# AdaLN transformer block on 8 cores: denser weight-mean units in the V projection, and K and Q norms interleaved by chunk

## The edit

Mean units are emitted at every second V tile and not at every fourth. K and Q norms are emitted in turn by chunk, with a square tile and a PSUM tile of their own for Q. The root and negation of the K maximum are done per chunk. The waits are on the tokens of the chunk before, and the wait of the Q matmuls for the stores has moved to the scaling that rewrites the stored tile.

```diff
-            if t % 4 == 0:
+            if t % 2 == 0:
                 emit_mean_unit()
...
+    g_sqq, sqq = alloc("sqq", [128, T], BF16, "right")
...
+          nc.psum_tensor("npsq", [128, T], F32) as npqt):
...
-        for c in range(NDC):
+        def emit_knorm(c):
...
-            p.wait(S, "S", eT)
+            if c >= 1:
+                p.wait(S, "S", eT, kmm_tok[c - 1])
             p.wait(S, "S", eS)
             p.inc(S.activation(sqb, Kc[:, c * T:(c + 1) * T], AF.Square), eS)
             tok_sq = p.cnt[eS]
             p.wait(TE, "T", eS, tok_sq)
-            p.wait(TE, "T", eV)
+            if c >= 1:
+                p.wait(TE, "T", eV, kmax_tok[c - 1])
...
             p.inc(V.reduce_max(Nk[:, c:c + 1], nps, axis=AXX), eV)
-        tok_nk = p.cnt[eV]
-        p.wait(S, "S", eV, tok_nk)
-        p.wait(S, "S", eS)
-        p.inc(S.activation(Nq, Nk, AF.Sqrt), eS)
-        tok_sn = p.cnt[eS]
-        p.wait(V, "V", eS, tok_sn)
-        p.wait(V, "V", eV)
-        p.inc(V.tensor_scalar(Nq, Nq, -1.0, None, ALU.mult), eV)
-        tok_negk = p.cnt[eV]
-        for c in range(NDC):
-            p.wait(S, "S", eV, tok_negk)
-            p.wait(S, "S", eT)
+            kmax_tok[c] = p.cnt[eV]
+            p.wait(S, "S", eV, kmax_tok[c])
             p.wait(S, "S", eS)
-            p.inc(S.activation(sqb, Qc[:, c * T:(c + 1) * T], AF.Square), eS)
+            p.inc(S.activation(Nq[:, c:c + 1], Nk[:, c:c + 1], AF.Sqrt), eS)
+            tok_sn = p.cnt[eS]
+            p.wait(V, "V", eS, tok_sn)
+            p.wait(V, "V", eV)
+            p.inc(V.tensor_scalar(Nq[:, c:c + 1], Nq[:, c:c + 1], -1.0,
+                                  None, ALU.mult), eV)
+            negk_tok[c] = p.cnt[eV]
+
+        def emit_qnorm(c):
+            p.wait(S, "S", eV, negk_tok[c])
+            if c >= 1:
+                p.wait(S, "S", eT, qmm_tok[c - 1])
+            p.wait(S, "S", eS)
+            p.inc(S.activation(sqq, Qc[:, c * T:(c + 1) * T], AF.Square), eS)
             tok_sq = p.cnt[eS]
             p.wait(TE, "T", eS, tok_sq)
-            p.wait(TE, "T", eS)
-            p.wait(TE, "T", "dc8", p.cnt.get("dc8", 0))
+            if c >= 1:
+                p.wait(TE, "T", eS)
...
-                p.inc(TE.matmul(nps[:, sl], bdiag, sqb[:, sl],
+                p.inc(TE.matmul(npsq[:, sl], bdiag, sqq[:, sl],
                                 start=True, stop=True), eT)
-            tok_nmm = p.cnt[eT]
+            qmm_tok[c] = p.cnt[eT]
             for par in range(2):
...
-                p.wait(S, "S", eT, tok_nmm)
+                p.wait(S, "S", eT, qmm_tok[c])
+                if c >= 1:
+                    p.wait(S, "S", eV, c8v_tok[c - 1])
                 p.wait(S, "S", eS)
-                p.inc(S.activation(qnr[rsl, :], nps[rsl, :], AF.Sqrt), eS)
+                p.inc(S.activation(qnr[rsl, :], npsq[rsl, :], AF.Sqrt), eS)
                 tok_qn = p.cnt[eS]
                 p.wait(V, "V", eS, tok_qn)
+                if c >= 1:
+                    p.wait(V, "V", "dc8", c8d_tok[c - 1])
                 p.wait(V, "V", eV)
...
                 p.dma(Y, "Y", "dc8", C8h[hh:hh + 1, :], c8s[rsl, :])
+            c8v_tok[c] = p.cnt[eV]
+            c8d_tok[c] = p.cnt["dc8"]
+
+        for c in range(NDC):
+            emit_knorm(c)
+            if c >= 1:
+                emit_qnorm(c - 1)
+        emit_qnorm(NDC - 1)
```

More of the change, by code:

```diff
@@ L559, in _build_nc_inner @@
     g_sqb, sqb = alloc("sqb", [128, T], BF16, "right")
+    g_sqq, sqq = alloc("sqq", [128, T], BF16, "right")
     g_qnr, qnr = alloc("qnr", [128, T], F32, "right")
     g_c8s, c8s = alloc("c8s", [128, T], BF16, "right")
-    with nc.psum_tensor("nps", [128, T], F32) as npt:
+    with (nc.psum_tensor("nps", [128, T], F32) as npt,
+          nc.psum_tensor("npsq", [128, T], F32) as npqt):
         nps = npt[:]
-        for c in range(NDC):
+        npsq = npqt[:]
+        kmax_tok = {}
+        kmm_tok = {}
+        qmm_tok = {}
+        negk_tok = {}
+        c8v_tok = {}
+        c8d_tok = {}
+        def emit_knorm(c):
             p.wait(S, "S", eV, tok_mstat)
@@ L577, in _build_nc_inner @@
                                 start=True, stop=True), eT)
-            tok_nmm = p.cnt[eT]
-            p.wait(V, "V", eT, tok_nmm)
+            kmm_tok[c] = p.cnt[eT]
+            p.wait(V, "V", eT, kmm_tok[c])
             p.wait(V, "V", eV)
             p.inc(V.reduce_max(Nk[:, c:c + 1], nps, axis=AXX), eV)
-        tok_nk = p.cnt[eV]
-        p.wait(S, "S", eV, tok_nk)
-        p.wait(S, "S", eS)
-        p.inc(S.activation(Nq, Nk, AF.Sqrt), eS)
-        tok_sn = p.cnt[eS]
-        p.wait(V, "V", eS, tok_sn)
-        p.wait(V, "V", eV)
-        p.inc(V.tensor_scalar(Nq, Nq, -1.0, None, ALU.mult), eV)
-        tok_negk = p.cnt[eV]
-        for c in range(NDC):
-            p.wait(S, "S", eV, tok_negk)
-            p.wait(S, "S", eT)
-            p.wait(S, "S", eS)
-            p.inc(S.activation(sqb, Qc[:, c * T:(c + 1) * T], AF.Square), eS)
+            kmax_tok[c] = p.cnt[eV]
+            p.wait(S, "S", eV, kmax_tok[c])
+            p.wait(S, "S", eS)
+            p.inc(S.activation(Nq[:, c:c + 1], Nk[:, c:c + 1], AF.Sqrt), eS)
[11 more added lines that the diff above has]
+            p.inc(S.activation(sqq, Qc[:, c * T:(c + 1) * T], AF.Square), eS)
             tok_sq = p.cnt[eS]
             p.wait(TE, "T", eS, tok_sq)
-            p.wait(TE, "T", eS)
-            p.wait(TE, "T", "dc8", p.cnt.get("dc8", 0))
+            if c >= 1:
+                p.wait(TE, "T", eS)
             for gq in range(4):
                 sl = slice(gq * 512, (gq + 1) * 512)
-                p.inc(TE.matmul(nps[:, sl], bdiag, sqb[:, sl],
+                p.inc(TE.matmul(npsq[:, sl], bdiag, sqq[:, sl],
                                 start=True, stop=True), eT)
-            tok_nmm = p.cnt[eT]
+            qmm_tok[c] = p.cnt[eT]
             for par in range(2):
@@ L625, in _build_nc_inner @@
         return nc
-    for g in [g_c8s, g_qnr, g_sqb, g_wc1, g_wc0]:
+    for g in [g_c8s, g_qnr, g_sqq, g_sqb, g_wc1, g_wc0]:
         g.__exit__(None, None, None)
```

## What the kernel has to compute

```python
mod = (_silu(L0_c) @ L0_wmod).reshape(L0_c.shape[0], 6, 1, -1)
sa, ca, ga, sb, cb, gb = (mod[:, 0], mod[:, 1], mod[:, 2], mod[:, 3], mod[:, 4], mod[:, 5])
...
h = _layernorm(x, axis=-1) * (1 + ca) + sa
x = x + ga * _L0_attn_ref(h, L0_attn_W_qkv)     # 16 heads of 64, softmax over 2048 keys
h = _layernorm(x, axis=-1) * (1 + cb) + sb
x = x + gb * _L0_ffn_ref(h, L0_ffn_w_gate, L0_ffn_w_up, L0_ffn_w_down)
...
def _weight_quant(w):
    scale = 1.0 / jnp.clip(jnp.mean(jnp.abs(w)), 1e-05)
    wq = jnp.clip(jnp.round(w * scale), -1.0, 1.0) / scale
```

## Where the time went without the edit

| what | us |
|---|---|
| kernel, median of 2 runs (3733.67 to 3742.77) | 3738.22 |
| the profiled execution, its own time | 3748.59 |
| its span on the slowest core (cores: 3709.3 to 3747.1) | 3747.1 |
| PE busy (TensorE matmul) | 2742.3 (73%) |
| DVE busy (VectorE) | 1644.8 (44%) |
| ACT busy (ScalarE) | 1124.0 (30%) |
| V projection, from its first matmul to the last evacuation but those behind it | about 438.6 to 500.2 |
| rest of the mean units and the statistics | 500.2 to 528.9 |
| stage of norms | 528.9 to about 638 |

### Profiler output for the unedited kernel

How to read it: one execution, slowest core, us unless ns; L and a number is a source line. 1 busy time by engine, 2 the same in 40 slices (tenths; PEclk the granted TensorE clock), 3 DMA queues, 4 the chain that set the end, 5 groups by cost and what they waited for, 6 DMA issues and landing times.

```text
span 3747.1 us, 30011 instructions; the slowest of 8 cores (3709.3 to 3747.1 us)
## 1 busy us (share of the span) xinstructions
PE 2742.3 (73%) x8156; PEld 758.7 (20%) x8156; DVE 1644.8 (44%) x2446; ACT 1124.0 (30%) x1207; POOL 381.3 (10%) x701
## 2 busy tenths in 40 slices
PE   7536743999999999999999997121857857856856
PEld 1112310211111111111111111010312312312322
DVE  0365453323333333424343333568463464464454
ACT  0120015323333333424333332234341242242232
POOL 0000000101111111101111010000200200200210
PEclk9758865666666666676666666555967967967977
DMA  6449721112111111111111113322414314314323
GB/s 210 156 151 245 188 105 28 45 35 51 51 44 38 46 51 51 51 26 51 51 51 45 35 47 115 129 90 70 129 51 135 124 57 135 118 62 132 114 69 110
DMA packets 192774, 327.38 MB, mean 87 GB/s; under 512 B 135985, under 2 KB 136242, under 8 KB 178274
## 3 DMA queue, kind: packets, MB, share of 16 engines
q0 software_dynamic: 62352, 165.72, 15.5%
q1 hardware_dynamic: 130258, 159.75, 13.6%
HBM read 289.68 MB, written 42.01 MB: 89 GB/s over the span
## 4 chain that ended last, share of the span: by engine, by line
PE 56%; DVE 21%; DMA 11%; ACT 6%; issue 4%; DVEq 1%; POOL 0%; ACTq 0%; SPq 0%; POOLq 0%
PE sps L750 13%; PE sps L743 13%; PE avps L787 5%; PE dops L791 5%; PE dps L1404 4%; PE gps L1226 3%; DMA tu<-ternu 3%; PE avps L783 3%; DVE gq L1336 3%; DVE vq L1363 2%; PE ups L1230 2%; PE bcps L809 2%; DMA td<-ternd 2%; PE modps L215 2%; DMA wc<-wqkvT 2%
## 5 line engine op out<-in xcount | busy, mean ns | idle before, releaser
L759 ACT ACTIVATE PT<-sps 128x1024 bf16<-128x1024 f32 x512 | 524.3, 1024 | 515.9 <-PE sps L750 515.7
L816 DVE RECIPROCAL bcsb<-bcps 128x512 bf16<-128x512 f32 x64 | 214.9, 3358 | 944.9 <-PE bcps L809 924.7
L743 PE MATMUL sps<-c,onesb 1*128 1x512 bf16 x1024 | 515.5, 603 | 9.6 <-DMA c<-C8h 8.6
L750 PE MATMUL sps<-Qc,Kc 64*128 64x512 bf16 x1024 | 519.0, 608 | 0.0
L1226 PE MATMUL gps<-hA,tg 128*128 128x512 bf16 x1024 | 254.3, 391 | 192.9 <-DVE hA L1116 98.4
L787 PE MATMUL avps<-PT,Vc 128*64 128x512 bf16 x512 | 233.0, 455 | 22.8 <-ACT PT L759 22.8
L1349 PE MATMUL dps<-gq,td 128*128 128x512 bf16 x256 | 129.5, 608 | 161.6 <-DVE gq L1336 161.6
L1230 PE MATMUL ups<-hA,tu 128*128 128x512 bf16 x1024 | 247.7, 386 | 0.0
L791 PE MATMUL dops<-PT,onecb 128*1 128x512 bf16 x512 | 216.5, 423 | 0.0
L1248 ACT ACTIVATE sgb<-gpb 128x512 f32<-128x512 f32 x128 | 80.6, 629 | 446.5 <-DVE gpb L1240 446.5
L1404 PE MATMUL dps<-gq,td 128*128 128x512 bf16 x768 | 175.2, 391 | 34.8 <-DMA td<-ternd 34.8
(11 more groups left out here) (173 smaller groups left out, 2839.0 us busy)
## 6 DMA issues: line engine op xcount, KB each, us to landing
tg<-terng POOLq DMA_DIRECT2D x128, 256.0 KB, 3.0
tu<-ternu POOLq DMA_DIRECT2D x128, 256.0 KB, 3.1
td<-ternd POOLq DMA_DIRECT2D x32, 1024.0 KB, 7.1
wmb<-wmod SPq DMA_DIRECT2D x8, 2048.0 KB, 8.6
xs<-xT SPq DMA_DIRECT2D x16, 1024.0 KB, 5.1
mb<-wgT SPq DMA_DIRECT2D x8, 2048.0 KB, 11.5
mb<-wuT SPq DMA_DIRECT2D x8, 2048.0 KB, 11.7
mb<-wdT SPq DMA_DIRECT2D x8, 2048.0 KB, 9.1
```

The costliest lines, as they stand in the source:

```text
L743: p.inc(TE.matmul(sps[sp][:, n2 * 512:(n2 + 1) * 512], onesb[0:1, :], cb[0:1, cs:cs + 512], start=True, stop=False), eT)
L750: p.inc(TE.matmul(sps[sp][:, n2 * 512:(n2 + 1) * 512], lhsT, Qc[bp:bp + 64, q0:q0 + 512], start=False, stop=True, tile_position=(bp, 0)), eT)
L759: p.inc(S.activation(PT[hb][:, kt * 1024:(kt + 1) * 1024], sps[sp], AF.Exp, scale=0.125), eS)
L816: p.inc(V.reciprocal(bcsb, bcps[:]), eV)
```

## Expected

Chains of waits between engines, with no engine full, were taken to set the time in the changed stretch. 21 us saved on the mean units less 12 lost in the norms gave 9 net, about 3729 us, range 3714 to 3744.

## Measured

About level: a run takes 0.27% less time than it did.

| | us |
|---|---|
| kernel before, median of 29 runs | 3742.77 |
| kernel after, median of 30 runs | 3731.53 |
| ratio of after to before, with its 95% interval | 0.9973 (0.9961 to 0.9984) |
| the profiled execution of after, its own time | 3731.2 |
| its span on the slowest core (cores: 3691.6 to 3729.7) | 3729.7 |

The change made the kernel about 10 us faster: 0.27% of 3742.77 us, with an interval from 6 to 15 us. The forecast was 9. Ratios leave out executions in which the cores of one die took longer at a lower granted clock, so they are not exactly quotients of the medians.

What follows compares the result with a forecast made beforehand.

Steps and rivals of the forecast that it cites:

- The mean units: V projection and its tail: all eight FFN-weight absolute-sum reductions beside V, about 7.5 us per unit, about 21 us less.
- The rival of longer loads: V projection: loads stretch to about 15 us, units cost nearly 10, tail shrinks only 7; about 3743 us; no separate chance.
- The norms: K and Q norms after the V projection: 14.9 us per chunk against 13.6, about 121 us in all, 12 us more.
- the interleaving hides nothing and exposes the K square: Norms on ScalarE, in program order: K part 6.9 us plus Q part 7.9 per chunk, gaining only the store wait.
- What came later: Attention and FFN, behind the norms: should only shift, with no size given.

## Looking back

### Why the prediction was right

**The main cause.** Moving the last four mean units from behind the V projection to beside it gives back 22 us, and the new order of the norms takes 12 of them. From the first V matmul to the norms the cores took 90.2 us before and 68.3 after; the stage of norms took 109.1 before and 121.1 after. Each part was run by itself. With the mean units alone the kernel took 3712.78 us, 0.9934 (0.9910 to 0.9958) of the kernel before, which took 3739.18 us in that series. With the norms alone it took 3747.07, 1.0020 (0.9999 to 1.0041), with a norms stage of 121.2 us. The whole change is 0.9973 (0.9961 to 0.9984). The two parts added give 0.9954, 7 us below that, which their intervals cover.

**The mean units: forecast 21 us less, measured 21.9.** The first to the last V matmul took 60.0 us before and 60.5 after, as a mean of the cores, and the rest up to the norms 30.2 and 7.8. So four reductions left the tail and cost the projection next to nothing. The estimate took a load (10.5 us) and a reduction (4.4) as a loop over two buffers, 7.5 us per unit, close to two V tiles at 3.6 us each, 7.2. In the trace of after the reductions start 7.2 to 8.6 us apart. Both paths being so close, the number didn't depend on which of them set the pace, and the runs show that it was mostly not the loop: only on one core, where the loads took 8.8 to 11.6 us, does the chain of waits go through load after load, and its projection took 63.0 us; on the other seven it took 59.6 to 60.6, and their chain goes mostly through V tiles, evacuations and reductions (on core 2 a reduction starts at 433.40 us and the next but one at 447.86: 7.2 us per unit). That the forecast hit this step owes something to the closeness of the two. Per pair of tiles VectorE works 6.9 us (4.4 for the reduction, two evacuations of 1.2), and TensorE 7.2.

**The rival of longer loads: only a little of it.** The danger named was that two loads always in flight on all cores would stretch each to about 15 us and the kernel end at 3743. Six loads are issued behind the first V matmul. On the profiled core of before the first four took 7.7 to 7.9 us and the last two, in the tail, 10.3 and 10.5; on that of after all six took 8.8 to 11.6. Over all cores the first four had a median of 8.0 us before and 9.1 after, all six one of 8.8 both times. So the denser loads took about 1 us longer, and the longest, 11.6 us, stayed well below 15.

**The norms: forecast 12 us more, measured 12.0.** The forecast said 14.9 us per chunk and 121 for the stage; the trace has 14.92 and 121.1. The K part grew and the Q part shrank. Before, the K pass took 38.7 us (528.94 to 567.68 on the profiled core) and the Q pass 70.2. After, eight K parts take 55.4 us (6.93 each) and the Q parts with the last scaling the rest of 121.1, which is 65.7. So K costs 16.7 us more and Q 4.5 less, since the Q matmuls no longer wait for the stores (8.0 us per chunk and not 8.7).

**What in the new order costs.** The prediction said that "the interleaving hides nothing and exposes the K square". The first half was right as a description and too wide as a cause. What costs is one 0.2 us root. Before, there was one for all chunks, behind the K pass, so the next K square ran beside the maximum of the chunk before:

```profile
533.12 1.91 ACT L570 ACTIVATE sqb<-Kc 128x2048 bf16<-128x2048 bf16 x1 [2.27 <-PE nps L576]
533.14 2.29 DVE L581 TENSOR_REDUCE Nk<-nps 128x1 f32<-128x2048 f32 x1 [4.41 <-PE nps L576]
```

After, each chunk has its own, issued ahead of the Q square. It must wait for the maximum, and whatever stands behind it on ScalarE waits too: 37.8 us of idle time in eight chunks. Two runs show it. With the root issued behind the Q part, all else the same, the period fell from 14.92 to 10.30 us and the stage from 121.1 to 90.2. With the interleaving undone and the root left in each K chunk, the stage stayed at 121.7 us. So the interleaving itself doesn't cost: with the late root it makes the stage 19 us shorter than the two passes of before.

The Q square's data had been ready since the projection, and in both orders it starts only when the instruction ahead of it on ScalarE is done, at 525.40 us behind the root and, with the root moved, at 508.08 behind the K square. That fits what the Trainium skill says in "PSUM — Partial Sum Buffer", section "Engine vs sequencer instructions": "ScalarE/VectorE/GpSimdE queues are strict FIFO". But the kernel also writes this order down: it has each of these instructions wait for the one ahead of it on ScalarE (`p.wait(S, "S", eS)`), so the traces here can't tell the queue from the written wait. The Trainium skill's "Perfetto Trace Analysis", section "Optimization Strategy", says that interleaving regimes with different busy engines may help. By the runs here it depends on the order on each engine: against 109.1 us with two passes, the stage took 90.2 us interleaved with the late root, and 121.1 interleaved with the root ahead.

**What came later only shifted.** From the first to the last exponential 1634.8 us before and 1636.8 after; seven of the eight cores have 1634.3 to 1635.4 after, and one has 1650.8. On that core TensorE was busy for 1544.0 us there, on another core for 1528.3 with the same 3638 matmuls recorded; why stays open, and it made this core the slowest of the profiled execution. Behind that, 1451.1 and 1450.4. The gain at the end of the norms reached the end of the kernel.

### What to carry to other kernels

Two chunks' work interleaved in the source overlapped here only when, on each engine, the independent instruction was issued ahead of the one that waits. Write out each engine's queue for one period and look for the short instruction that waits longest: here 0.2 us of work held ScalarE for 4.7 us, and moving it took the kernel from 0.9973 to 0.9923 of before, more than the whole change had given. And judge the parts of a change apart: a gain of 22 us and a loss of 12 in neighbouring stages look like a small gain of 10. And ask of a forecast path whether another is as long: here two paths of 7.5 and 7.2 us per unit gave the same time, so the time alone could not tell which was right.

### What the runs showed of the hardware

The V projection doesn't always run at one clock. In the run with the mean units alone, two cores took 76 to 77 us from the first V matmul to the norms, and six took 67 to 70. The windows of core 6 (stretch and its length, busy us of PE, PEld, DVE, ACT and POOL with the number of instructions, granted clock, DMA share, GB/s), and behind them those of core 2 in the same execution:

```profile
412.90:440.00 27.10, 27.08 (x96) 10.88 (x97) 17.46 (x8) 0.00 (x0) 0.00 (x0) 0.75 0.76 264
440.00:489.80 49.80, 43.62 (x167) 18.65 (x165) 38.94 (x26) 0.00 (x0) 0.00 (x0) 0.79 0.49 174
```

```profile
428.60:496.60 68.00, 59.61 (x257) 26.29 (x262) 56.40 (x33) 0.04 (x1) 0.00 (x0) 0.93 0.58 201
```

These are means over stretches with several clocks. A window in which V tiles follow one another shows single values; core 5 first, then core 6:

```profile
440.00:480.00 40.00, 38.25 (x175) 16.61 (x174) 37.15 (x16) 0.00 (x0) 0.00 (x0) 1.00 0.88 295
440.00:480.00 40.00, 40.00 (x154) 16.60 (x153) 31.98 (x16) 0.00 (x0) 0.00 (x0) 0.81 0.61 216
```

Cores 0 to 5 were granted 1.00 there (2.4 GHz), cores 6 and 7 0.81, which is neither 1.2 nor 2.4 GHz. The chain of waits on core 6 shows each V tile at that clock, and TensorE never waiting:

```profile
461.20 4.20 PE vpsB L514 x16
465.41 4.20 PE vpsA L514 x16
469.61 4.20 PE vpsB L514 x16
473.81 4.20 PE vpsA L514 x16
478.01 0.54 PE vpsB L514 x2
```

A tile followed the last after 4.20 us there. On the core of the changed kernel whose timeline stands above, two tiles with no wait between them started 3.45 us apart (477.88 and 481.33). The median load on core 6 was 8.3 us against 9.0 on core 2. There, then, not the loads but the clock set the stage. The same value, 0.81, stands in other places of these traces, each time on cores 4 and 5 or on cores 6 and 7, among them in the V stretch of the run with the norms alone (4 and 5, 96.8 and 98.0 us) and of the run with the late root (6 and 7), in the FFN of the latter (4 and 5), and in attention in the run with the norms alone (6 and 7, 1649.0 and 1659.9 us from the first to the last exponential, against 1634 to 1637 on the others). The kernel before and the changed kernel have it nowhere in their profiled executions. What lowered the clock on those cores and not on others, no run here tells.

The activations of this kernel cost by the elements of a row, hardly by the rows: the roots of 1 x 2048 took 1.87 us and the squares of 128 x 2048 1.91 us, the root of 128 x 1 0.20 us. Function, type and place differ between them, and no run changes the rows alone. So the 16 roots, of one row each, fill about 30 of the 62 us for which ScalarE is busy in the norms of the changed kernel (window from 496.7 to 617.9 us).
